# When a gated-delta layer and its expert layer read their raw weights: loads moved into the norm, and waits moved to the first reader

## The chip, the cores and the metric

The kernel runs on one core of a Trainium2 chip. A core has five engines with instruction streams of their own: PE (TensorE, matrix products), ACT (ScalarE), DVE (VectorE), POOL (GpSimd) and SP (SyncE, which here only issues transfers and waits). They meet through semaphores. The metric is the time of one execution on the device in microseconds (us), lower being better; the time of a kernel is the median over its runs.

## The reference

The input is 16 sequences of 512 tokens with 256 channels, in single precision. Two blocks follow one another, each added to its own input after a layer norm:

```
x = x + layernorm(attn(layernorm(x)))
x = x + layernorm(experts(layernorm(x)))
```

`attn` is a gated delta rule with 16 heads: projections to q, k, v with a short causal convolution, a decay `g = -exp(A_log) * softplus(x @ w_a + dt_bias)` for each token and head, a recurrence over the tokens, a gated norm and an output projection. `experts` routes each token to 2 of 8 small experts:

```
V = x @ Wv.T + bv
r = V @ Wg.T + bg ;  c = norm of V @ Wp.T over 8 parts
s = ln(r) * g_r + b_r + sigmoid(alpha) * (ln(c) * g_c + b_c)
w, sel = softmax over the top 2 of s
out = V + sum over sel of w * (silu(V @ W1[e].T + b1[e]) @ W2[e].T + b2[e])
```

## The kernel before

The kernel has three phases, one after the other, parted by a barrier of all engines (`Phase.finish`).

**The norm** (`phase_norm`) takes one sequence after the other through 16 tiles. A tile is loaded by SP (`n_load`, L401), measured on DVE (`n_bn`, L406), normalised on ACT (L430), turned on PE, copied by ACT and stored by SP (`n_store`, L450). The order of the steps is written out by hand in `NORM_ORDER`; the number behind a step's name says how many slots later than its load it is issued. Four buffers hold the tiles, so the load of tile i waits until ACT has read tile i - 4. `loads_later(t)` puts a few other loads on SP's queue at chosen slots. At its end SP stores the scaled output weight (L488) and waits for it.

**The recurrent stage** (`phase_delta`) walks 8 pairs of heads over the 16 sequences, 128 slots in all, in an order that is also written out by hand. Its preamble has two parts. On SP, `load_first` issues the first x and QKV weights, then seven raw weights of the expert layer (L1230): Wv, W1, Wr, bv, b1, the router's rows and alpha. They go into the last tiles of `acc`, the array of 64 tiles that later collects the attention's output; those tiles are written for the first time at step `c_acc0` of sequence 12. On the other engines, `decay_gates` turns the gates into decays and, beside that, multiplies the expert weights with each other (W1 by Wv, Wr by Wv), so that the experts can start from the normalised x. POOL, PE and ACT each wait in it for all seven loads:

```
pool.wait_ge(s_we, ALL_IN)
...
pe.wait_ge(s_we, ALL_IN)
...
act.wait_ge(s_we, ALL_IN)
act.activation(alpha, alpha, ACT.Tanh, scale=0.5).then_inc(s_wa, 1)
act.wait_ge(s_v, 1)
act.activation(az, z, ACT.Abs).then_inc(s_a, 1)
```

The chain of the decays runs from DVE's sum (L1285) over ACT (L1291 to L1297), DVE (L1300, L1302), PE (L1305), DVE, PE (L1322) and ACT (L1326) to a store that SP waits for; the first projection of the stage (L726) stands behind it. The made weights are stored to `w_dram` by ACT (L1344).

**The experts** (`phase_experts`) take the 16 sequences through a third order written by hand, `EXPERT_ORDER`. DVE measures a tile (`x_bn1`, L1533; L1491, L1496), POOL raises the variance to the power -1/2 (`x_rs1`, L1499), DVE makes the shift (L1502), ACT normalises (L1480), PE transposes (L1547), and products with the made weights follow (L1562, L1593), then the values (L1731, with Wv), the biases (L1737, with b2v), the weighted hidden units (L1716, with the mask `spread`) and the output (L1744, with W2). Before its first tile, SP issues five loads (L1452: the made weights, Wv, b2v twice, W2), all on one semaphore, and POOL builds constants and masks (L1460 to L1471). PE and DVE wait there for all five loads and all of POOL's steps:

```
for eng in (pe, dve):
    eng.wait_ge(s_w, 16 * len(loads))
    eng.wait_ge(s_set, n_set[0])
```

Of the kernel before, what the change touches and what calls it, by code (L numbers as in the profile page):

```python
# [29 lines left out]
P = 128  # L30
D = 256
KT = D // P
# [9 lines left out]
NTILE = NB * CH  # L42
# [307 lines left out]
N_LAG = lags_of(NORM_ORDER)  # L350
N_LAGS = max(N_LAG.values())
BUILD = 3


def phase_norm(nc, c, later, x, w_ab, xT_dram, gate_tok, w_out, norm_w, wo_dram, a_log, dt_bias, alog, dtb):

    with Phase(nc) as ctx:
        sb = lambda name, shape, dt=F32: ctx.enter_context(nc.sbuf_tensor(name, shape, dt))
# [11 lines left out]
        s = Steps(nc, ctx)  # L370
        s.series("n_dve", ["n_bn", "n_mv", "n_ve"])

        s_wo, s_ws, s_small = ctx.semaphore("n_wo_in"), ctx.semaphore("n_wo_scaled"), ctx.semaphore("n_small_in")

        def loads_later(t):


            if t == 0:
                sp.dma_start(wab[:], w_ab).then_inc(s.sem("n_wab_in"), 16)
            if t == 2:  # L380
                sp.dma_start(alog[:], a_log.partition_broadcast(P)).then_inc(s_small, 16)
                sp.dma_start(dtb[:], dt_bias.partition_broadcast(P)).then_inc(s_small, 16)
                sp.dma_start(normw[:], norm_w).then_inc(s_wo, 16)
                sp.dma_start(wo[:], w_out.rearrange("n p h d -> p n (h d)")).then_inc(s_wo, 16)
# [104 lines left out]
        for q in range(NX):  # L489
            sp.wait_ge(s.sem(f"n_xT_out{q}"), 16 * NB // NX)  # L490
        sp.wait_ge(s_small, 48)
        ctx.finish()


# [19 lines left out]
def phase_delta(nc, c, a, w_dram, wo_dram, xT_dram, g_dram, gate_tok, acc, alog, dtb):  # L514

    with Phase(nc) as ctx:
# [3 lines left out]
        pe, act, dve, pool, sp = nc.tensor, nc.scalar, nc.vector, nc.gpsimd, nc.sync  # L520
        s = Steps(nc, ctx)
        s_we, s_wp, s_wd, s_wo, s_wa = [ctx.semaphore(n) for n in ("e_in", "e_pe", "e_dve", "e_pool", "e_act")]
        ALL_IN = 16 * 7
        REST = CH - 1
        w_qkv, w_gate = a["w_qkv"], a["w_gate"]

# [531 lines left out]
        def stage_c(i, p):  # L1058
# [75 lines left out]
            def emit(m):  # L1134
# [47 lines left out]
                if (yield f"c_acc{m}"):  # L1182
                    s.need(dve, i, f"c_out{m}")
                    tile = acc[:, bass.ds((i % NB) * CH + m, 1), :].rearrange("p a d -> p (a d)")
                    if isinstance(i, int) and i == NB - 4 and m == 0:
                        dve.wait_ge(s_we, ALL_IN + 16)
                    if isinstance(i, int) and i < NB:
                        ins = dve.tensor_copy(tile, ps_a[m % 2][:, 0:D])
                    else:
                        ins = dve.tensor_tensor(tile, tile, ps_a[m % 2][:, 0:D], ALU.add)  # L1190
                    s.done(ins, f"c_acc{m}")
# [15 lines left out]

        s_out = ctx.semaphore("g_out")

        flat = acc[:, NTILE - 16:NTILE, :].rearrange("p m d -> p (m d)")  # L1210
        n_r = N_R
        part = lambda at, n: flat[:, at:at + KT * n].rearrange("p (k n) -> p k n", k=KT)
        wv, wvn, w1e, bvb = part(0, D), part(512, D), part(1024, E * INNER), part(1536, P)
        wr, bvc, alpha = part(1792, n_r), flat[:, 2048:2048 + KT], flat[:, 2052:2053]
        ew = expert_tiles(flat[:, 2560:2560 + N_EW])

        def load_first():


            load_x(0, 0, 0)  # L1220
            pair = w_qkv[0:1].rearrange("a p n -> p (a n)")
            for j in range(4):
                s.loaded(sp.dma_start(wqkv[:, :, j * P:(j + 1) * P],
                                      pair[:, 0:KT * N_QKV].rearrange("p (k n) -> p k n", k=KT)[:, :, j * P:(j + 1) * P]),
                         f"wqkv_in{j}")
            s.loaded(sp.dma_start(wq[:, KT * N_QKV:], pair[:, KT * N_QKV:]), "tap_in")
            for dst, src in ((wv, a["Wv"]), (w1e, a["W1"]), (wr, a["Wr"]), (bvc, a["bv"]), (ew["b1c"], a["b1"]),
                             (ew["rows"], a["router_rows"].partition_broadcast(P)),
                             (alpha, a["alpha"].partition_broadcast(P))):
                sp.dma_start(dst, src).then_inc(s_we, 16)  # L1230
            load_x(1, 1, 1)
            s.loaded(sp.dma_start(wg[:], w_gate[0:1].rearrange("a p k n -> p (a k) n")), "wg_in")
            s.loaded(sp.dma_start(wo[:], wo_dram[0:1].rearrange("a p h d -> p (a h) d")), "wo_in")
            sp.wait_ge(s_out, 32)
            load_rows(0)
            load_rows(1)
            load_x(2, 2, 0)
            load_rows(2)
            load_x(3, 3, 1)
            load_rows(3)  # L1240
            with sp.Fori(4, NB, 2) as b:
                for par in range(2):
                    load_x(b + par, b + par, par)
                    load_rows(b + par)

        def decay_gates():
# [10 lines left out]
            cross = ps_a  # L1257
            tall = bu

            pool.wait_ge(s_we, ALL_IN)  # L1260
            pool.tensor_copy(bvb, bvc.unsqueeze(2).broadcast_to([P, KT, P])).then_inc(s_wo, 1)
            pe.wait_ge(s_we, ALL_IN)
            for m in range(KT):
                for k in range(KT):
                    ins = pe.transpose(cs[:, m * D + k * P:m * D + (k + 1) * P], wv[:, k, m * P:(m + 1) * P], c["ident"][:])
# [19 lines left out]
            dve.tensor_tensor(by_head(z), by_head(at0), spread(dtb[:]), ALU.add).then_inc(s_v, 1)  # L1285
            dve.wait_ge(s_wp, 1)
            dve.tensor_copy(wvn, cs[:].rearrange("p (m n) -> p m n", m=KT)).then_inc(s_wd, 1)
            act.wait_ge(s_we, ALL_IN)
            act.activation(alpha, alpha, ACT.Tanh, scale=0.5).then_inc(s_wa, 1)
            act.wait_ge(s_v, 1)  # L1290
            act.activation(az, z, ACT.Abs).then_inc(s_a, 1)  # L1291
# [49 lines left out]
            pool.tensor_tensor(rows_e[:, 3, :], rows_e[:, 3, :], rows_e[:, 4, :], ALU.add).then_inc(s_wo, 1)  # L1341
            act.wait_ge(s_wo, 7)
            act.wait_ge(s_wd, n_wd)
            act.dma_start(w_dram, flat[:, 2560:2560 + N_EW]).then_inc(s_we, 16)  # L1344
            act.wait_ge(s_v, 6)
            pe.wait_ge(s_a, 7)
            dve.wait_ge(s_a, 7)
# [12 lines left out]
def build(nc, a, out):  # L1360

    with ExitStack() as ctx:
        sb = lambda name, shape, dt=F32: ctx.enter_context(nc.sbuf_tensor(name, shape, dt))
        xT_dram = nc.dram_tensor("xT_scratch", [NB + 1, P, KT, T], F32).ap()
        g_dram = nc.dram_tensor("g_scratch", [(NIT + 1) * NU, P], F32).ap()
        wo_dram = nc.dram_tensor("wo_scratch", [NP, P, 2, D], F32).ap()
        w_dram = nc.dram_tensor("w_scratch", [P, N_EW], F32).ap()
        acc = sb("acc", [P, NTILE, D])
        c, s_const, n_const, later = make_constants(nc, ctx, sb)
        for eng in (nc.tensor, nc.vector, nc.scalar):  # L1370
            eng.wait_ge(s_const, n_const)
        with ExitStack() as gates:
            gate = lambda name, width: gates.enter_context(nc.sbuf_tensor(name, [P, width], F32))
            gate_tok = [gate(f"gate_tok{k}", NIT * NU + NU) for k in range(2)]
            alog, dtb = gate("g_alog", H), gate("g_dtb", H)
            phase_norm(nc, c, later, a["x"], a["w_ab"], xT_dram, [g[:, 0:NIT * NU] for g in gate_tok], a["w_out"],
                       a["norm_w"], wo_dram, a["A_log"], a["dt_bias"], alog, dtb)
            phase_delta(nc, c, a, w_dram, wo_dram, xT_dram, g_dram, gate_tok, acc, alog, dtb)
        phase_experts(nc, c, a, w_dram, acc, out)


def phase_experts(nc, c, a, w_dram, acc, out):

    with Phase(nc) as ctx:
# [57 lines left out]
            s.series(name, [f"{name}{k}" for k in range(2)])  # L1442


        s_w = ctx.semaphore("e_w_in")
        loads = [(made[:], w_dram), (wv[:], a["Wv"]), (b2v[0:E + 1, :], a["b2v"]), (b2v[HALF:HALF + E + 1, :], a["b2v"]), (w2[:], a["W2"])]
        s_set = ctx.semaphore("e_set_pool")
        n_set = [0]

        def load_weights():  # L1450
            for dst, src in loads:
                sp.dma_start(dst, src).then_inc(s_w, 16)  # L1452

        def build_step(ins):
            ins.then_inc(s_set, 1)
# [100 lines left out]
        def router_products(i, p):  # L1556
            if (yield "q_mm"):
                s.need(pe, i, "x_xT")
                free(pe, i, "q_mm")
                for m in range(CH):  # L1560
                    for k in range(KT):
                        ins = pe.matmul(rb[:, m * NR:(m + 1) * NR], xT[p][:, k, m * P:(m + 1) * P], wrx[:, k, :],  # L1562
# [25 lines left out]
        def hidden(i, p, m):  # L1588
            if (yield f"h_mm{m}"):
                s.need(pe, i, "x_xT")  # L1590
                free(pe, i, f"h_mm{m}")
                for k in range(KT):
                    ins = pe.matmul(hb[m][:], w1x[:, k, m * P:(m + 1) * P], xT[p][:, k, :], start=k == 0,  # L1593
                                    stop=k == KT - 1)
# [15 lines left out]
        def route(i, p):  # L1610
# [41 lines left out]
                       "r_bias")  # L1652
            if (yield "t_max"):
                s.need(dve, i, "r_bias")
                settle(dve, still[:, 8:10])
                for m in range(CH):
                    ins = dve.max(top[:, m, :], score[:, m, :])
# [53 lines left out]
            if (yield "w_mm"):  # L1711
                s.need(pe, i, "w_T")
                free(pe, i, "w_mm")
                for m in range(KT):
                    at = m * HALF
                    ins = pe.matmul(wb[m][:], spread[at:at + E, m * P:(m + 1) * P], weT[at:at + E, :], start=True, stop=True)  # L1716
# [6 lines left out]
        def values(i, p, half):  # L1723
            o = [ob[2 * half + k][:, 0:D] for k in range(2)]
            tok = [slice((2 * half + k) * P, (2 * half + k + 1) * P) for k in range(2)]
            if (yield f"w_V{half}"):
                s.need(pe, i, "x_xT")
                s.need(pe, i - 1, f"o_n{half}")
                for j in range(2):
                    for k in range(KT):  # L1730
                        ins = pe.matmul(o[j], xT[p][:, k, tok[j]], wv[:, k, :], start=k == 0, stop=False)  # L1731
                s.done(ins, f"w_V{half}")
            if (yield f"w_b{half}"):
                s.need(pe, i, "w_T")
                for k in range(2):
                    at, m = k * HALF, 2 * half + k
                    ins = pe.matmul(ob[m][:, 0:D], weT[at:at + E + 1, m * P:(m + 1) * P], b2v[at:at + E + 1, :],  # L1737
# [1 line left out]
                s.done(ins, f"w_b{half}")  # L1739
            if (yield f"w_out{half}"):  # L1740
                s.need(pe, i, "w_hw0", "w_hw1")
                for j in range(2):
                    for k in range(KT):
                        ins = pe.matmul(o[j], hw[p][:, k, tok[j]], w2[:, k, :], start=False, stop=k == KT - 1)  # L1744
# [40 lines left out]
        dve.wait_ge(s_still, 1)  # L1785
        load_weights()
        build_masks()
        for eng in (pe, dve):
            eng.wait_ge(s_w, 16 * len(loads))
            eng.wait_ge(s_set, n_set[0])  # L1790
        for t in range(NB + E_LAGS):
            body(t)

# [46 lines left out]
```

## Time and profile before

| | us |
|---|---|
| median of 3 runs | 4919.47 |
| lowest and highest run | 4919.23, 4924.09 |
| profiled execution, its time | 4924.64 |
| profiled execution, its span | 4923.4 |
| PE busy in the span | 4785.2 |
| DVE, ACT, POOL busy in the span | 4203.2, 3474.7, 3142.9 |

The span runs from the first to the last instruction of the profile. Times inside a trace are counted from its start; the norm ends, and the recurrent stage begins, near 101.7 us, and the experts begin near 4590.4 us. A busy share is an average over the three phases, which have different limits; what a wait is worth is read at its place in the timeline.

### The profile page before, as it was taken

How to read it: one execution, taken by the hardware profiler on the slowest of the kernel's cores; microseconds unless marked ns; L12 is line 12 of the kernel's file. 1: busy time of each engine (PE TensorE's matmuls, PEld its weight loads, DVE VectorE, ACT ScalarE, POOL GpSimd, SP SyncE). 2: the span in 40 equal slices, each digit the busy share in tenths (PEclk: the TensorE clock that was granted, in tenths of full speed). 3: DMA queues.
4: the chain of work that ended last, by engine and by line, in shares of the span. 5: the costliest groups of instructions: out<-in, count | busy, mean ns of one | idle time of the engine just before them, and what ended most of it. 6: DMA issues, size and time to landing. Idle time of an engine off the chain costs nothing. (4 is left out here: it accounts for less than half of the span.)

```text
span 4923.4 us, 149087 instructions
## 1 busy us (share of the span) xinstructions
PE 4785.2 (97%) x44460; PEld 3847.8 (78%) x44460; DVE 4203.2 (85%) x9904; ACT 3474.7 (71%) x10299; POOL 3142.9 (64%) x4494
## 2 busy tenths in 40 slices
PE   7899999999999999999999999999999999999798
PEld 7688887888788887888788887888788878887565
DVE  3788888888888888888888888888888889998576
ACT  4677777777777777777777777777777777777443
POOL 3566666666666666666666666666666666777465
PEclk9999999999999999999999999999999999999898
DMA  5101111011101111011110111011010111111010
GB/s 194 49 34 41 42 34 49 33 39 36 43 34 37 40 33 46 32 39 42 38 40 32 39 41 39 32 39 47 32 40 32 39 41 48 51 53 45 18 39 31
DMA packets 123093, 210.98 MB, mean 43 GB/s; under 512 B 13154, under 2 KB 78836, under 8 KB 122868
## 3 DMA queue, kind: packets, MB, share of 16 engines
q1 hardware_dynamic: 121668, 207.24, 12.2%
q8 instruction: 119, 1.95, 0.2%
q10 hardware_dynamic: 1200, 0.92, 0.1%
q14 instruction: 106, 0.87, 0.1%
HBM read 188.32 MB, written 19.79 MB: 42 GB/s over the span
## 5 line engine op out<-in xcount | busy, mean ns | idle before, releaser
L741 DVE SCALAR_TENSOR_TENSOR cv<-ps_a,wqkv,cv 128x511 f32<-128x511 f32 (+2 forms) x1536 | 1134.5, 745 | 72.9 <-ACT cv L734 35.8
L945 POOL TENSOR_TENSOR bm<-bat,mask 128x256 f16<-128x256 f32 x1536 | 1030.0, 692 | 0.1
L726 PE MATMUL ps_a<-xin,wqkv 128*128 128x512 f32 x2048 | 996.2, 609 | 2.4 <-issue 1.3
L1006 DVE TENSOR_TENSOR tt<-tt,b 128x256 f16<-128x256 f16 x1536 | 640.4, 417 | 164.0 <-PE b L1001 144.9
L940 POOL TENSOR_TENSOR tt<-bat,first 128x512 f16<-128x512 f32 x256 | 297.4, 1162 | 726.9 <-PE b L1027 726.8
L995 ACT ACTIVATE m<-b 128x256 f16<-128x256 f32 x1536 | 581.3, 387 | 217.5 <-PE b L990 207.4
L734 ACT ACTIVATE cv<-ps_a,wqkv 128x512 f32<-128x512 f32 x512 | 351.9, 687 | 498.9 <-PE ps_a L726 498.9
L1048 ACT CAST tt<-bu 128x256 f16<-128x256 f32 x1536 | 573.6, 373 | 101.9 <-PE bu L1043 83.9
L1180 PE MATMUL ps_a<-wout,yT 128*128 128x256 f32 x2048 | 561.0, 397 | 0.5 <-ACT yT L1174 0.5
L726 PEld LDWEIGHTS ps_a<-xin,wqkv 128*128 128x128 f32 x2048 | 350.1, 191 | 250.8 <-issue 250.7
L873 PE MATMUL ps_b<-wgate,xin 128*128 128x256 f32 x2048 | 503.0, 389 | 0.3 <-DVE ss L827 0.3
L1001 PEld LDWEIGHTS b<-m,tt 128*128 128x128 f16 x6144 | 351.7, 98 | 120.3 <-issue 72.7
L922 DVE SCALAR_TENSOR_TENSOR bat<-ps_a,w,dec 128x256 f32<-128x256 f32 x1024 | 434.7, 476 | 5.7 <-issue 0.4
L1043 PE MATMUL bu<-tt,m 128*128 128x64 f16 x6144 | 431.8, 193 | 0.9 <-ACT tt L1048 0.8
L990 PE MATMUL b<-tt,bm 128*128 128x64 f16 x6144 | 424.1, 194 | 7.9 <-DVE tt L1006 5.4
L1001 PE MATMUL b<-m,tt 128*128 128x64 f16 x6144 | 426.0, 193 | 1.7 <-ACT tt L1048 0.7
L990 PEld LDWEIGHTS b<-tt,bm 128*128 128x128 f16 x6144 | 317.4, 98 | 118.3 <-issue 56.6
L873 PEld LDWEIGHTS ps_b<-wgate,xin 128*128 128x128 f32 x2048 | 370.0, 191 | 40.5 <-DVE ss L827 0.5
L1180 PEld LDWEIGHTS ps_a<-wout,yT 128*128 128x128 f32 x2048 | 361.9, 192 | 34.3 <-ACT yT L1174 0.7
L1116 PE MATMUL co<-uu,bat 128*128 128x128 f32 x2048 | 387.6, 281 | 0.0
L1151 POOL TENSOR_TENSOR rms<-rms,minus_half 128x2 f32<-128x2 f32 x512 | 359.3, 702 | 40.0
L1043 PEld LDWEIGHTS bu<-tt,m 128*128 128x128 f16 x6144 | 336.8, 98 | 42.9 <-ACT m L995 0.9
(230 smaller groups left out, 12064.8 us busy)
## 6 DMA issues: line engine op xcount, KB each, us to landing
xin<-xT_scratch SPq DMA_DIRECT2D x128, 512.0 KB, 3.3
grow<-g_scratch SPq DMA_DIRECT2D x128, 512.0 KB, 4.1
gam<-g_scratch SPq DMA_DIRECT2D x256, 96.0 KB, 2.8
n_x<-in_x SPq DMA_DIRECT2D x16, 512.0 KB, 3.7
xT_scratch<-n_xT SPq DMA_DIRECT2D x16, 512.0 KB, 2.6
out_y<-e_yo SPq DMA_DIRECT2D x16, 512.0 KB, 2.7
gate_tok<-in_x SPq DMA_DIRECT2D x56, 128.0 KB, 2.6
wqkv<-in_w_qkv SPq DMA_DIRECT2D x32, 128.0 KB, 2.9
```

Of the source, the lines that this page charges most:

```text
L726: ins = pe.matmul(ps[:], wqkv[:, k, j * P:(j + 1) * P], xin[p][:, k, :], start=k == 0, stop=k == KT - 1)
L741: s.done(dve.scalar_tensor_tensor(y[:, r:], ps[:, 0:T - r], tap[:, j, TAPS - 1 - r:TAPS - r], y[:, r:], ALU.mult, ALU.add), f"a_tap{j}{r}")
L873: ins = pe.matmul(ps_b[:, m * 2 * DV:(m + 1) * 2 * DV], xin[p][:, k, t], wg[:, k, :], start=k == 0, stop=k == KT - 1)
L922: ins = dve.scalar_tensor_tensor(bat[:, p:p + 2, u, :], ps[:, n * 2 * P:(n + 1) * 2 * P] .rearrange("p (q t) -> p q t", q=2), col(w1[p], u ...
L945: s.done(pool.tensor_tensor(half_of(bm[:, l, units(g), :], l, 1), half_of(bt[:, units(g), :], l, 1), half_of(c["mask"][:, l, :].unsqueeze( ...
L990: ins = pe.matmul(half_bank(bank, l)[:, k], bm[:, l, u, :], half_of(tt[:, 0], l, 0)[:, u], start=True, stop=True)
L995: s.done(act.mul(half_of(m1[:, l, units(g), :], l, 0), half_bank(bank, l), -1.0), f"b_Me{l}{g}")
L1001: ins = pe.matmul(half_bank(bank, l)[:, k], tt[:, 1, u, :], half_of(m1[:, l], l, 0)[:, u], start=True, stop=True)
L1006: s.done(dve.tensor_tensor(even, even, half_bank(bank, l), ALU.add), f"b_Ve{l}{g}")
L1043: ins = pe.matmul(half_bank(bu, l)[:, k], m1[:, l, u, :], half_of(tt[:, 1], l, 1)[:, u], start=True, stop=True)
L1048: s.done(act.copy(half_of(tt[:, 1, units(g), :], l, 1), half_bank(bu, l)), f"b_Ue{l}{g}")
L1180: ins = pe.matmul(ps_a[m % 2][:, 0:D], yT[:, h, :], wo[:, h, :], start=h == 0, stop=h == 1)
```

## The change

The seven raw loads leave `load_first`. They are issued by SP in the norm, in slot 8 of `loads_later`, ahead of that slot's tile load, on a semaphore of their own, which SP waits for at the end of the norm. The three waits in `decay_gates` go, since the barrier between the phases stands behind SP's wait. The places in `acc` are the same; a helper, `raw_weights`, gives both phases the same views. In the experts the loads get four semaphores, and the common wait of PE and DVE ahead of the first tile goes; for the first tile, each step that reads a loaded weight or a mask waits for it itself.

```diff
+WEIGHTS_AT = 8
+def raw_weights(acc):
+    flat = acc[:, NTILE - 16:NTILE, :].rearrange("p m d -> p (m d)")
+    part = lambda at, n: flat[:, at:at + KT * n].rearrange("p (k n) -> p k n", k=KT)
+    made = flat[:, 2560:2560 + N_EW]
+    return (part(0, D), part(512, D), part(1024, E * INNER), part(1536, P), part(1792, N_R), flat[:, 2048:2048 + KT],
+            flat[:, 2052:2053], expert_tiles(made), made)
...
+            if t == WEIGHTS_AT:
+                wv, _, w1e, _, wr, bvc, alpha, ew, _ = raw_weights(acc)
+                for dst, src in ((wv, a["Wv"]), (w1e, a["W1"]), (wr, a["Wr"]), (bvc, a["bv"]), (ew["b1c"], a["b1"]),
+                                 (ew["rows"], a["router_rows"].partition_broadcast(P)),
+                                 (alpha, a["alpha"].partition_broadcast(P))):
+                    sp.dma_start(dst, src).then_inc(s_raw, 16)
...
         sp.wait_ge(s_small, 48)
+        sp.wait_ge(s_raw, 16 * 7)
...
-                        dve.wait_ge(s_we, ALL_IN + 16)
+                        dve.wait_ge(s_we, 16)
...
-            for dst, src in ((wv, a["Wv"]), (w1e, a["W1"]), (wr, a["Wr"]), (bvc, a["bv"]), (ew["b1c"], a["b1"]),
-                             (ew["rows"], a["router_rows"].partition_broadcast(P)),
-                             (alpha, a["alpha"].partition_broadcast(P))):
-                sp.dma_start(dst, src).then_inc(s_we, 16)
...
-            pool.wait_ge(s_we, ALL_IN)
...
-            pe.wait_ge(s_we, ALL_IN)
...
-            act.wait_ge(s_we, ALL_IN)
...
-        s_w = ctx.semaphore("e_w_in")
+        s_w = {name: ctx.semaphore(f"e_{name}_in") for name in ("made", "wv", "b2v", "w2")}
...
             if (yield "q_mm"):
+                if i == 0:
+                    pe.wait_ge(s_w["made"], 16)
...
             if (yield f"h_mm{m}"):
+                if i == 0:
+                    pe.wait_ge(s_w["made"], 16)
...
             if (yield "t_max"):
+                if i == 0:
+                    dve.wait_ge(s_set, n_set[0])
...
             if (yield "w_mm"):
+                if i == 0:
+                    pe.wait_ge(s_set, n_set[0])
...
             if (yield f"w_V{half}"):
+                if i == 0:
+                    pe.wait_ge(s_w["wv"], 16)
...
             if (yield f"w_b{half}"):
+                if i == 0:
+                    pe.wait_ge(s_w["b2v"], 32)
...
             if (yield f"w_out{half}"):
+                if i == 0:
+                    pe.wait_ge(s_w["w2"], 16)
...
-        for eng in (pe, dve):
-            eng.wait_ge(s_w, 16 * len(loads))
-            eng.wait_ge(s_set, n_set[0])
```

## Rows read from the trace of the kernel before

**Rows 1.** The page: its head and the busy time of each engine.
```profile
span 4923.4 us, 149087 instructions
...
PE 4785.2 (97%) x44460; PEld 3847.8 (78%) x44460; DVE 4203.2 (85%) x9904; ACT 3474.7 (71%) x10299; POOL 3142.9 (64%) x4494
```
**Rows 2.** Waits, 0 to 160 us: waiter <- what ended it: us, times, longest.
```profile
ACT acc L1289 <- DMA acc<-in_alpha: 20.0, 1, 20.0
...
PE cs L1265 <- DMA acc<-in_alpha: 14.5, 1, 14.5
```
**Rows 3.** Timeline, 100 to 135 us: start, duration, engine, line [idle before].
```profile
101.70 1.23 DVE L1285 TENSOR_TENSOR tinv<-gate_tok,g_dtb 128x1024 f32<-128x1024 f32 x1 [3.45 <-PEq L109]
...
104.58 0.43 SPq L1230 DMA_DIRECT2D acc<-in_Wv  x1
...
107.42 0.43 SPq L1230 DMA_DIRECT2D acc<-in_alpha  x1
...
112.32 1.11 PE L1265 MATMUL cs<-ident,acc 128*128 128x128 f32 x4 [14.45 <-DMA acc<-in_alpha]
...
112.40 1.04 ACT L1291 ACTIVATE tinv<-tinv 128x1024 f32<-128x1024 f32 x1
...
120.60 1.98 PE L1305 MATMUL b<-tinv,upper 128*128 128x512 f32 x4 [0.22 <-DVE tinv L1302]
...
125.47 3.67 PE L726 MATMUL ps_a<-xin,wqkv 128*128 128x512 f32 x8 [1.26 <-issue]
```
**Rows 4.** Timeline at the start of the experts, 4583.5 to 4602 us.
```profile
4590.46 0.07 DVE L1784 MEMSET e_still<- 128x16 f32 x1 [1.70 <-PEq L109]
...
4593.42 0.40 POOL L1471 TENSOR_SCALAR_AFFINE_SELECT e_spread<-e_spread 8x256 f32<-8x256 f32 x1
4595.09 1.41 DVE L1533 BATCH_NORM_STATS2 e_stats<-acc 128x6 f32<-128x256 f32 x4 [4.56 <-DMA e_w<-in_W]
...
4597.00 0.17 DVE L1496 TENSOR_SCALAR e_rstd<-e_mv 128x4 f32<-128x4 f32 x1
4597.33 1.02 POOL L1499 TENSOR_TENSOR e_rstd<-e_rstd,minus_half 128x4 f32<-128x4 f32 x1 [3.51 <-DVE e_rstd L1496]
4598.38 0.16 DVE L1502 SCALAR_TENSOR_TENSOR e_shift<-e_mv,e_rstd 128x4 f32<-128x4 f32 x1 [1.21 <-POOL e_rstd L1499]
...
4598.58 2.07 ACT L1480 ACTIVATE e_xf<-acc,e_shift,e_rstd 128x256 f32<-128x256 f32 x4 [11.46 <-DVE e_shift L1502]
...
4600.80 1.51 PE L1547 MATMUL e_t<-ident,e_xf 128*128 128x128 f32 x6 [12.50 <-ACT e_xf L1480]
```
**Rows 5.** Windows: length, busy time (instructions) by engine, granted clock, DMA share, GB/s.
```profile
132.00:149.25 17.25, 8.85 (x19) 4.39 (x20) 7.89 (x16) 5.79 (x14) 5.75 (x9) 0.51 0.10 30
...
4634.25:4641.25 7.00, 7.00 (x23) 5.99 (x23) 3.24 (x17) 1.57 (x3) 2.67 (x3) 0.52 0.00 0
```
**Rows 6.** DMA issues, 100 to 126 us: count, size, us to landing.
```profile
wout<-wo_scratch SPq DMA_DIRECT2D x1, 256.0 KB, 6.0
```
**Rows 7.** Timeline of the norm, 28 to 46 us: SP, DVE and POOL.
```profile
31.20 0.34 SPq L450 DMA_DIRECT2D xT_scratch<-n_xT  x1
...
33.16 0.33 SPq L401 DMA_DIRECT2D n_x<-in_x  x1
...
44.37 1.39 DVE L406 BATCH_NORM_STATS2 n_stats<-n_x 128x6 f32<-128x256 f32 x4
44.53 0.70 POOL L391 TENSOR_SCALAR n_wo<-n_wo,n_normw 128x512 f32<-128x512 f32 x1
```
**Rows 8.** DMA issues, 0 to 160 us: the norm's loads of x and of the output weight.
```profile
n_x<-in_x SPq DMA_DIRECT2D x16, 512.0 KB, 3.7
...
n_wo<-in_w_out SPq DMA_DIRECT2D x1, 2048.0 KB, 12.4
```
**Rows 9.** The chain that ended last, 4600 to 4690 us: start, duration, piece.
```profile
4636.26 5.88 PE e_ob L1744 x16
...
4673.75 3.50 PE e_ob L1744 x16
```

More of the change, by code:

```diff
@@ L352, with phase_norm @@
 BUILD = 3
-def phase_norm(nc, c, later, x, w_ab, xT_dram, gate_tok, w_out, norm_w, wo_dram, a_log, dt_bias, alog, dtb):
+WEIGHTS_AT = 8
[5 more added lines that the diff above has]
+            flat[:, 2052:2053], expert_tiles(made), made)
+def phase_norm(nc, c, later, x, w_ab, xT_dram, gate_tok, w_out, norm_w, wo_dram, a_log, dt_bias, alog, dtb, acc, a):
     with Phase(nc) as ctx:
@@ L371, in phase_norm @@
         s.series("n_dve", ["n_bn", "n_mv", "n_ve"])
+        s_raw = ctx.semaphore("n_raw_in")
         s_wo, s_ws, s_small = ctx.semaphore("n_wo_in"), ctx.semaphore("n_wo_scaled"), ctx.semaphore("n_small_in")
@@ L522, in phase_delta @@
         s_we, s_wp, s_wd, s_wo, s_wa = [ctx.semaphore(n) for n in ("e_in", "e_pe", "e_dve", "e_pool", "e_act")]
-        ALL_IN = 16 * 7
         REST = CH - 1
@@ L1208, in phase_delta @@
         s_out = ctx.semaphore("g_out")
-        flat = acc[:, NTILE - 16:NTILE, :].rearrange("p m d -> p (m d)")
         n_r = N_R
[L1212 to L1215, printed above, removed]
+        wv, wvn, w1e, bvb, wr, bvc, alpha, ew, made = raw_weights(acc)
         def load_first():
@@ L1343, in decay_gates @@
             act.wait_ge(s_wd, n_wd)
-            act.dma_start(w_dram, flat[:, 2560:2560 + N_EW]).then_inc(s_we, 16)
+            act.dma_start(w_dram, made).then_inc(s_we, 16)
             act.wait_ge(s_v, 6)
@@ L1376, in build @@
             phase_norm(nc, c, later, a["x"], a["w_ab"], xT_dram, [g[:, 0:NIT * NU] for g in gate_tok], a["w_out"],
-                       a["norm_w"], wo_dram, a["A_log"], a["dt_bias"], alog, dtb)
+                       a["norm_w"], wo_dram, a["A_log"], a["dt_bias"], alog, dtb, acc, a)
             phase_delta(nc, c, a, w_dram, wo_dram, xT_dram, g_dram, gate_tok, acc, alog, dtb)
@@ L1442, in phase_experts @@
             s.series(name, [f"{name}{k}" for k in range(2)])
-        s_w = ctx.semaphore("e_w_in")
-        loads = [(made[:], w_dram), (wv[:], a["Wv"]), (b2v[0:E + 1, :], a["b2v"]), (b2v[HALF:HALF + E + 1, :], a["b2v"]), (w2[:], a["W2"])]
+        s_w = {name: ctx.semaphore(f"e_{name}_in") for name in ("made", "wv", "b2v", "w2")}
+        loads = [("made", made[:], w_dram), ("wv", wv[:], a["Wv"]), ("b2v", b2v[0:E + 1, :], a["b2v"]),
+                 ("b2v", b2v[HALF:HALF + E + 1, :], a["b2v"]), ("w2", w2[:], a["W2"])]
         s_set = ctx.semaphore("e_set_pool")
@@ L1450, in load_weights @@
         def load_weights():
-            for dst, src in loads:
-                sp.dma_start(dst, src).then_inc(s_w, 16)
+            for name, dst, src in loads:
+                sp.dma_start(dst, src).then_inc(s_w[name], 16)
         def build_step(ins):
```

## The prediction

> **What bounds the kernel now.** I read the page first: TensorE is busy 97% of a span of 4923.4 us [rows 1]. Almost all of that is the long recurrent stage, which the change doesn't touch, so whatever the change is worth must lie in the two places where TensorE stands still: the step from the norm into the recurrent stage and the step from there into the experts. Next I read the waits of the first 160 us. ACT waits 20.0 us and PE 14.5 us for one DMA, the load of alpha, which is the last of seven raw expert weights [rows 2]. Then the timeline of that place shows when each engine could have begun: DVE starts the phase at 101.70, SP issues the seven loads from 104.58 on, and PE and ACT come only at 112.3 [rows 3]. The timeline at the start of the experts, read the same way, shows DVE idle 4.56 us for the last weight (W2), and behind it POOL, ACT and PE in a single chain [rows 4]. Last I read the clock by windows, because a start after idle time is a start at half rate [rows 5].
>
> **The front: the wait in decay_gates.** The idle times of 20.0 and 14.5 us are not the gain, since the engines had nothing to do before the phase began at 101.70. Three chains leave that point.
> - ACT and DVE: ACT's first long step (L1291) reads what DVE's L1285 writes. L1285 ends at 101.70 + 1.23 = 102.93 in both kernels; with 0.04 us to hand it over (in the experts DVE's L1502 ends at 4598.54 and ACT's L1480 starts at 4598.58 [rows 4]) L1291 starts at 102.97. It started at 112.40 [rows 3]. That is 9.43 us earlier, and Exp, Ln and DVE's two steps follow as they did.
> - PE: its transposes (L1265) move from 112.32 to about 101.8, 10.5 us. Before PE's next meeting point with the other chain (L1305) it sat idle 0.22 us for DVE [rows 3], so it was early by that; after the change it is early by 0.22 + (10.5 - 9.4) = 1.3 us. It doesn't become the bound.
> - The loads that the first projection needs (x and the QKV weights) are issued ahead of 104.58. Priced with the slowest landing of this stretch, 6.0 us [rows 6], they are in by 110.6. The projection (L726) starts at 125.47 - 9.43 = 116.0, so they stay hidden with 5 us to spare.
> So ACT and DVE's chain decides, and the front gains **9.43 us**. Everything behind it (the store of the decays, the rows that SP reads back, the first slots) hangs on this chain and moves with it. SP's seven issues leave this place, 107.42 + 0.43 - 104.58 = 3.3 us of SP; the loads behind them come earlier by that, but SP's next stop is the decay store, so this is worth nothing by itself.
>
> **The loads in the norm.** At slot 8 SP gets seven issues of 0.43 us with 0.04 between them, 3.3 us as above. SP is free from 31.54 (its store of tile 3) and issues the load of tile 8 at 33.16, when ACT has released the buffer [rows 7]. The seven hold it until 31.6 + 3.3 = 34.9, so that load is 1.7 us late. A load of x lands 3.7 us after its issue [rows 8], so at 38.6 where it was 36.9; DVE reads tile 8 at 44.37 [rows 7]. The cover is 7.5 us before and 5.8 us after, and it holds for landings of up to 9.5 us. Cost: nothing; were the cover gone, each microsecond past it would delay the norm by one. At the norm's end SP waits once more, behind its wait for the scaled output weight, and one more semaphore is cleared. No row shows a wait that is met at once: it lies between nothing and one SP issue, 0.43 us [rows 3]. I take 0.05, near the lower end, since the gap between two issues is 0.04.
>
> **The experts.** DVE no longer stands from its memset (4590.53) to 4595.09 [rows 4]; its first step starts at about 4590.56, 4.53 us earlier, and it hands the variance (L1496) to POOL at 4597.17 - 4.53 = 4592.64. But POOL is still building the masks: the last one (L1471) runs from 4593.42 to 4593.82, and POOL was idle 3.51 us from then to its power step at 4597.33 [rows 4]. The power step can therefore start at 4593.90 at the earliest, so the gain is **3.43 us** and not 4.53: what is late next is POOL's mask building, which the change leaves ahead of POOL's first step. ACT's normalisation and PE's transposes (4600.80) follow rigidly.
> A mask step beside DVE's work isn't seen in the experts before. Bounds: no stretch at all, or full exclusion, by which the masks end later by the time of DVE's steps (4597.17 - 4595.09 = 2.08 us) and the gain falls to 1.35. In the norm DVE's statistics run beside a POOL step of 0.70 us and take 1.39 us, where the same step alone took 1.41 [rows 4, 7]; so I take no stretch. The Trainium skill (SBUF — State Buffer, Who interferes with whom) speaks a little against this: DVE and GpSimd lock each other out where DVE has two SBUF inputs or runs in a two-port mode, and L1496 may be such a step. By that the gain would be some 0.2 us less, an estimate from the 0.17 us of L1496; no run here shows the pair.
> The eleven new waits (ten on PE, one on DVE) are met when they are reached: the last weight is in by 4595.09, and PE's first reader stands behind its transposes, which begin at 4600.80 - 3.43 = 4597.4 [rows 4]. Between nothing and 11 x 0.04 = 0.44 us; I take 0.05, since most stand behind other waits.
>
> **The sum.** 9.43 + 3.43 - 0.05 - 0.05 = 12.8 us. The profiled execution took 4924.64 us (1.2 us around its span), so it would be 4911.8. It stands 5.2 us above the median of the runs, 4919.47, and is like the slowest of them (4924.09). Nothing that was cut hangs on that difference, so for the median I forecast 4919.47 - 12.8 = **4906.7 us**, 0.26% faster. About 0.2% (9.8 us, that is 4909.6) is what a measurement of this kernel can tell from no change, so the forecast lies just past the edge.
>
> **Rivals.**
> 1. The clock moves the result. After each of the two starts TensorE's granted clock is at its lower level (1.2 GHz) for stretches: 17.25 us at 0.51 with 8.85 us of PE work in the front, 7.00 us at 0.52 with PE busy throughout in the experts [rows 5]. The second costs about half of 7.00, 3.4 us; in it the output product (L1744) takes 5.88 us against 3.50 at full clock [rows 9]. Where such a stretch falls depends on when PE idles and starts, which the change shifts by 9.4 us in the front and shortens in the experts (PE idle 12.5 us [rows 4], then about 9.1). If one fewer falls on full work, the time is 4906.7 - 3.4 = 4903.3; if one more does, 4910.1, no change that can be told. For it: the runs of before already differ by 4.9 us. Against a large effect: hundreds of PE-bound slots are the same. The Trainium skill (TensorE: Matmul & The Clock Gate, What's actually happening) says that the chip judges activity in periods that don't start with the kernel, so the same work can meet it differently from run to run; that would widen the result and not move its middle.
> 2. The masks or a small wait eat the experts' part: with the full exclusion above 4906.7 + 2.1 = 4908.8, with the whole of the 3.43 lost 4910.1.
> 3. The front doesn't pay: something else that ran during the wait becomes the bound, so that only the experts gain: 4919.47 - 3.4 = 4916.1. Against it: each input of the first steps is in at 102 or lands by 110.6.
> 4. Slower: SP's seven loads make the load of tile 8 so late that the norm slips. It decides from a landing past 44.37: even the longest landing of the front, 12.4 us for 2 MB [rows 8], gives 34.9 + 12.4 = 47.3, a slip of 2.9 us and 4909.6 in all. To lose what is won it must land 22.3 us after its issue, at 57.2; to be slower by 0.2% 32.1 us after, which gives 4929.3. Nothing in the profile is near.
>
> **How the numbers follow.** The forecast with the clock about as before (4905 to 4909.5) has 0.60. The clock's help (4901 to 4905) has 0.13, its harm or the masks' (4909.6 to 4914) 0.20, the front unpaid 0.03, the slip 0.04. So faster 0.73, no change 0.23, slower 0.04. The range 4902 to 4912 leaves out the last two cases and the outer ends of the second and third, some 0.15.
>
> **What would show it.** In the profile after: no wait for alpha in decay_gates; L1291 at about 103.0 and the first projection at 116.0; the seven issues at 31.6 in the norm, tile 8's load at 34.9 and the phase behind the norm still at 101.7; in the experts POOL's power step (L1499) directly behind the last mask, with no idle time between, and PE's transposes 3.4 us nearer to the phase's begin. I am wrong if the phase begins later than 101.8, if the first projection waits for a load, if the masks end late, or if the low-clock stretches change by more than one.

## The result, and the profile after

| | before | changed |
|---|---|---|
| median, us (21 runs each, same comparison) | 4922.97 | 4913.41 |
| lowest, highest | 4914.22, 4929.07 | 4904.51, 4919.74 |
| profiled execution, its time | 4924.64 | 4912.48 |

The ratio is 0.9982, with a 95% interval of 0.9975 to 0.9989: faster by 0.18%, 8.8 us, where 12.8 us were forecast. The median of 4913.41 lies 1.4 us above the range. Note the left column: over 21 runs the kernel before has a median 3.5 us above that of its first three.

The page of the changed kernel: the span is 12.2 us shorter, and PE is busy 2.9 us longer for the same instructions [rows 1].

```profile
span 4911.2 us, 149095 instructions
...
PE 4788.1 (97%) x44460; PEld 3850.4 (78%) x44460; DVE 4199.8 (86%) x9904; ACT 3471.4 (71%) x10299; POOL 3138.4 (64%) x4494
```

Its waits from 0 to 160 us. Nobody waits for alpha any more [rows 2]; PE and ACT stand only for the barrier ahead of the phase.

```profile
ACT acc L1295 <- PEq L109: 9.5, 1, 9.5
...
PE cs L1272 <- PEq L109: 4.0, 1, 4.0
```

The timeline of its norm answers to [rows 7]. The seven issues run from 30.88 to 34.53, the load of tile 8 comes at 34.58, some two microseconds late (the profile's norm runs 0.7 us ahead of the earlier one, so it was due at 32.5), and DVE reads that tile at 43.66, in its old rhythm.

```profile
30.88 0.43 SPq L396 DMA_DIRECT2D acc<-in_Wv  x1
...
34.10 0.43 SPq L396 DMA_DIRECT2D acc<-in_alpha  x1
...
34.58 0.43 SPq L418 DMA_DIRECT2D n_x<-in_x  x1
...
43.66 1.39 DVE L423 BATCH_NORM_STATS2 n_stats<-n_x 128x6 f32<-128x256 f32 x4
```

The timeline of its front answers to [rows 3].

```profile
101.11 0.40 POOL L1269 COPY acc<-acc 128x256 f32<-128x256 f32 x1 [19.12 <-POOLq L109]
...
101.14 1.45 DVE L1292 TENSOR_TENSOR tinv<-gate_tok,g_dtb 128x1024 f32<-128x1024 f32 x1 [3.60 <-PEq L109]
...
102.62 1.06 ACT L1297 ACTIVATE tinv<-tinv 128x1024 f32<-128x1024 f32 x1 [1.30 <-DVE tinv L1292]
...
110.99 3.71 PE L1311 MATMUL b<-tinv,upper 128*128 128x512 f32 x4
...
115.60 0.60 ACT L1332 ACTIVATE vtok<-b 128x512 f32<-128x512 f32 x1 [7.41 <-PE b L1328]
...
117.42 3.67 PE L743 MATMUL ps_a<-xin,wqkv 128*128 128x512 f32 x8 [0.86 <-issue]
```

From DVE's sum to the first projection it takes 117.42 - 101.14 = 16.28 us where it took 125.47 - 101.70 = 23.77: 7.5 us won, not 9.4. Two things differ from a mere shift. DVE's sum lasts 1.45 us instead of 1.23, with POOL's copy beside it. And the decay products (L1311) last 3.71 us instead of 1.98, so ACT's first eviction comes 115.60 - 110.99 = 4.61 us after their start; in the kernel before that was 3.05 us.

The timeline of its experts' start answers to [rows 4].

```profile
4577.75 0.52 POOL L1467 MEMSET e_we<- 128x512 f32 x1 [4.81 <-POOLq L109]
...
4580.80 0.39 POOL L1478 TENSOR_SCALAR_AFFINE_SELECT e_spread<-e_spread 8x256 f32<-8x256 f32 x1
4581.27 1.02 POOL L1506 TENSOR_TENSOR e_rstd<-e_rstd,minus_half 128x4 f32<-128x4 f32 x1
...
4584.65 1.97 PE L1554 MATMUL e_t<-ident,e_xf 128*128 128x128 f32 x8 [8.98 <-ACT e_xf L1487]
```

The power step stands directly behind the last mask, as forecast, and PE's transposes begin 6.90 us after the phase's first POOL step, where they began 10.42 us after it. But from these transposes to the first value products the changed kernel takes 28.11 us, the kernel before 23.74. First the kernel before, whose transposes begin at 4600.80 [rows 4], then the changed one:

```profile
4624.54 3.62 PE L1731 MATMUL e_ob<-e_wv,e_xT 128*128 128x256 f32 x16
...
4612.76 3.62 PE L1748 MATMUL e_ob<-e_wv,e_xT 128*128 128x256 f32 x16
```

In the changed kernel the windows show a mean granted clock of 0.70 over this stretch; between the two levels, 0.5 (1.2 GHz) and 1.0, that is the lower one for some 60% of it.

```profile
4584.60:4612.90 28.30, 20.68 (x73) 13.19 (x74) 12.87 (x71) 10.56 (x21) 14.86 (x6) 0.70 0.00 1
```

So the profile says: 7.5 and 3.5 us won where the change was made, some 4 us lost behind the second place, and 4.6 us fewer in the untouched 4460 us between. Were the losses the change's doing, or chance? The experiments ask that.

### The profile page after: what moved, and what is told of

Same layout as the page of the kernel before. It is cut to its first block and busy times, and to the rows that moved or that the text cites. A ratio compares the mean times of both kernels' runs of the same rounds, so it can differ in the third digit from the quotient of the medians.

```text
span 4911.2 us, 149095 instructions
## 1 busy us (share of the span) xinstructions
PE 4788.1 (97%) x44460; PEld 3850.4 (78%) x44460; DVE 4199.8 (86%) x9904; ACT 3471.4 (71%) x10299; POOL 3138.4 (64%) x4494
```

## Experiments

Theory A: both waits pay in full, and the rest is chance of TensorE's clock. Theory B: the earlier starts are themselves given back, since PE now does the first work at the low clock. The first four kernels ran on one chip, with 28 runs of the kernel before beside them (median 4924.85).

**e1, the loads alone.** The diff up to the experts; the experts as before.

```diff
-        s_w = {name: ctx.semaphore(f"e_{name}_in") for name in ("made", "wv", "b2v", "w2")}
+        s_w = ctx.semaphore("e_w_in")
...
+        for eng in (pe, dve):
+            eng.wait_ge(s_w, 16 * len(loads))
+            eng.wait_ge(s_set, n_set[0])
```

> Only the seven raw loads move into the norm; the experts keep their common wait for all loads and masks. Theory A (both waits pay in full, the missing 3 to 4 us of the change are chance): 9.4 us under the kernel before, ratio 0.9981. Theory B (the earlier starts are given back by TensorE's low clock: in the front the decay products run at 1.2 GHz, in the experts the first tiles do): 7.5 us under before, ratio 0.9985, and PE from the phase's start (DVE's first sum) to the first projection takes 16.3 us against 23.8 before and 14.3 by A.

Measured: 4914.44 us (11 runs), ratio 0.9978 [0.9969, 0.9987], 10.4 us under. The front took 16.28 us, as B had it. The time lies nearer to A's, but its interval holds both forecasts (0.9981 and 0.9985) and decides nothing. Its first value products came 28.06 us after the transposes, although here the experts are those of before: that loss isn't the change's.

**e2, the experts' waits alone.** The kernel before with the diff in the experts only.

```diff
-        for eng in (pe, dve):
-            eng.wait_ge(s_w, 16 * len(loads))
-            eng.wait_ge(s_set, n_set[0])
```

> Only the experts' waits move to the first reader; the raw loads stay in the preamble of the recurrent stage. Theory A: 3.4 us under before, ratio 0.9993. Theory B: the power step starts 3.4 us earlier, but the time from PE's first transpose to the first tile's value products, 23.9 us before, grows by about as much (28.3 us in the changed kernel's profile), so the total is within 1 us of before, ratio 1.0000.

Measured: 4920.05 us (11 runs), ratio 0.9991 [0.9982, 1.0000], 4.8 us under, as A had it, though the interval reaches B. The transposes come 6.90 us after the begin, the value products 27.50 us behind them, which is near B's 28.3; e1 and e4 show the same length with the experts of before.

**e3 and e4, the changed kernel and the kernel before once more, unchanged.**

> The changed kernel once more, for a second profile of the same program. Theory A: the low-clock stretches fall elsewhere; the front may take 14.3 us instead of 16.3, and the experts from PE's first transpose to their end 322.6 us as before the change instead of 326.6; time about 12.8 us under before, ratio 0.9974. Theory B: again 16.3 us in the front and about 326 us in the experts; ratio 0.9982.

> The kernel before once more, for a second profile of the same program: ratio 1.0000. Theory A: the front's decay products may run at the low clock here too (before: DVE's first sum to the first projection 23.8 us, then up to 25.6) and the experts from PE's first transpose to their end may take up to 326 us. Theory B: 23.8 us and 322.6 us again, to a few tenths.

Measured: e3 4908.23 us (6 runs), ratio 0.9967 [0.9955, 0.9979]; e4 4922.97 us (11 runs), ratio 0.9997 [0.9988, 1.0006]. The second comparison gave 15 to 17 us where the first had given 8.8. e4's profile is the answer to the question above. This is its front, the same program as [rows 3]:

```profile
101.19 1.23 DVE L1285 TENSOR_TENSOR tinv<-gate_tok,g_dtb 128x1024 f32<-128x1024 f32 x1 [3.49 <-PEq L109]
...
111.34 1.04 ACT L1291 ACTIVATE tinv<-tinv 128x1024 f32<-128x1024 f32 x1
...
120.90 3.71 PE L1305 MATMUL b<-tinv,upper 128*128 128x512 f32 x4
...
125.51 0.60 ACT L1326 ACTIVATE vtok<-b 128x512 f32<-128x512 f32 x1 [8.61 <-PE b L1322]
...
127.33 3.24 PE L726 MATMUL ps_a<-xin,wqkv 128*128 128x512 f32 x7 [0.82 <-issue]
```

The kernel before has the slow decay products too: 3.71 us for them, 125.51 - 120.90 = 4.61 us to the eviction, and 26.14 us for the whole front. In e2, with the same front, the products took 1.93 us and the eviction came 2.75 us after their start:

```profile
119.36 1.93 PE L1305 MATMUL b<-tinv,upper 128*128 128x512 f32 x4
...
122.11 0.60 ACT L1326 ACTIVATE vtok<-b 128x512 f32<-128x512 f32 x1 [5.69 <-PE b L1322]
```

And e4 took 27.61 us from the transposes to the value products. So the 23.74 us of the first profile were the lucky draw, and the changed kernel's 28.11 the ordinary one.

**e5, the low clock taken out of the experts' start.** The changed kernel with products on PE that nobody reads, into columns of a PSUM bank that the kernel never uses. This and the next three ran on a second chip, with 29 runs of the kernel before (median 4925.44).

```diff
+        def warm(n):
+            for k in range(n):
+                pe.matmul(ob[3][:, D:2 * D], c["ident"][:], acc[:, k, :], start=True, stop=True)
...
         load_weights()
+        warm(7)
         build_masks()
...
                 s.done(ins, "q_mm")
+                if isinstance(i, int) and i < 2:
+                    warm(3)
```

> The changed kernel with products whose result nobody reads, in unused columns of a PSUM bank: seven ahead of the first tile's transposes in the experts, three behind the router products of tiles 0 and 1. Clock theory (the experts' start scatters because TensorE runs its first tiles at 1.2 GHz): from the first tile's transposes to its value products 26.7 to 28.1 us in the changed kernel's profiles become 24 us or less, the time 3 to 4 us under e8. Rival (that stretch is set by ACT, DVE and POOL, whose steps do not know the clock): 26.7 to 28.1 us again and a time within 1 us of e8, or over it by the products' own time.

Measured: 4909.89 us (7 runs), ratio 0.9969 [0.9957, 0.9980]. In e8, the changed kernel beside it, PE's timeline reads

```profile
4589.70 1.97 PE L1555 MATMUL e_t<-ident,e_xf 128*128 128x128 f32 x8 [8.99 <-ACT e_xf L1488]
...
4600.42 1.94 PE L1555 MATMUL e_t<-ident,e_xf 128*128 128x128 f32 x8 [2.26 <-issue]
...
4617.64 3.62 PE L1749 MATMUL e_ob<-e_wv,e_xT 128*128 128x256 f32 x16
```

and in e5

```profile
4583.26 5.72 PE L1463 MATMUL e_ob<-acc,ident 128*128 128x256 f32 x14 [2.12 <-PEq L109]
4590.11 1.09 PE L1558 MATMUL e_t<-ident,e_xf 128*128 128x128 f32 x8 [1.14 <-ACT e_xf L1491]
...
4598.37 1.06 PE L1558 MATMUL e_t<-ident,e_xf 128*128 128x128 f32 x8 [0.92 <-issue]
...
4611.56 3.62 PE L1754 MATMUL e_ob<-e_wv,e_xT 128*128 128x256 f32 x16
```

The same eight transposes take half the time, and the value products come 21.45 us after the first of them instead of 27.94. The mean granted clock over this stretch is 1.00 in e5 and 0.70 in e8; in the kernel before, whose stretch took 23.74 us, it was 0.87, and in e3 (26.74 us) 0.77. The clock theory of that stretch is shown: its length follows PE's rate. In the mean of the runs e5 is 3.1 us under e8, with a standard error (the scatter to be expected of such a difference) of 2.0. So about half of the 6.5 us is seen in the total, and the runs of e5 alone exclude neither nothing nor the whole.

**e6, the two waits on POOL.** The masks are built after slot 1, and POOL's copy waits for DVE's sum.

```diff
-        build_masks()
         for t in range(NB + E_LAGS):
             body(t)
+            if t == 1:
+                build_masks()
...
+            pool.wait_ge(s_v, 1)
             pool.tensor_copy(bvb, bvc.unsqueeze(2).broadcast_to([P, KT, P])).then_inc(s_wo, 1)
```

> The changed kernel with POOL's masks built behind the first tile's power step, and with POOL's copy of the bias in the preamble of the recurrent stage waiting for DVE's sum. If the masks are what the power step waits for, it starts 2.4 us after the experts' begin instead of 3.52; if POOL's copy blocks DVE's sum, that sum takes 1.23 us again instead of 1.45 and ACT's first long step starts 1.27 us behind it instead of 1.48. Together 1.3 us under e8. Rival: the masks then stand before the second tile's power step and the gain is given back there.

Measured: 4913.91 us (11 runs), ratio 0.9980 [0.9971, 0.9989], the same as e8. Both local expectations came true: the sum takes 1.23 us again with POOL's copy behind it, and the transposes start 4588.37 - 4582.66 = 5.71 us after the experts' first load instead of 6.90.

```profile
101.35 1.23 DVE L1293 TENSOR_TENSOR tinv<-gate_tok,g_dtb 128x1024 f32<-128x1024 f32 x1 [3.65 <-PEq L109]
...
102.64 0.40 POOL L1270 COPY acc<-acc 128x256 f32<-128x256 f32 x1 [20.48 <-DVE tinv L1293]
...
4582.66 0.33 SPq L1460 DMA_DIRECT2D e_made<-w_scratch  x1
...
4588.37 1.97 PE L1555 MATMUL e_t<-ident,e_xf 128*128 128x128 f32 x8 [7.79 <-ACT e_xf L1488]
...
4589.00 0.40 POOL L1479 TENSOR_SCALAR_AFFINE_SELECT e_spread<-e_spread 8x256 f32<-8x256 f32 x1
4589.48 1.02 POOL L1507 TENSOR_TENSOR e_rstd<-e_rstd,minus_half 128x4 f32<-128x4 f32 x1
```

The rival is there as well: the second tile's power step now stands directly behind the last mask. Of an effect of 1.3 us the total can say nothing.

**e7, e5 and e6 joined, with six unread products ahead of the experts instead of seven, and five at the norm's end.**

```diff
+        for k in range(5):
+            pe.matmul(turn[0][0][:, 0:D], c["ident"][:], xT[0][:, 0, 0:D], start=True, stop=True)
         for k in later:
             pass
```

> e5 and e6 joined, and five products that nobody reads on PE at the norm's end. Clock theory: the front's decay products run at full clock more often, 2.75 to 3.05 us from the first of them to the first turned row instead of 4.07 to 4.61; 5 to 7 us under e8 in all. Rival: 1.3 us as e6.

Measured: 4912.07 us (11 runs), ratio 0.9975 [0.9966, 0.9984], 1.8 us under e8 in the mean, with a standard error of 1.7: nearer to the rival's 1.3 than to the 5 to 7 us of the clock theory, although the value products come 21.46 us after the transposes. The products at the norm's end were a miss: the recurrent stage began at 102.56 instead of 101.34, and its decay products were slow all the same (4.67 us to the eviction).

**e8, the changed kernel a third time.**

> The changed kernel a third time. Chance: a ratio to the kernel before between 0.9967 and 0.9982, near 0.9974, and a front of 15.6 to 16.3 us from DVE's sum to the first projection; if the change lost something by itself, 0.9982 again.

Measured: 4914.49 us (11 runs), ratio 0.9975 [0.9966, 0.9984]; front 15.61 us.

**e9, e7 without the products at the norm's end,** and **e10 and e11, the two kernels once more**, on a third chip beside 20 runs of the kernel before (median 4923.51).

> e7 without the products at the norm's end, which had moved the begin of the recurrent stage from 101.3 to 102.6 us: begin at 101.3 again, PE's transposes 5.7 us after the experts' first load and the first value products 21.5 us behind them. Clock theory: 5 to 8 us under e10. Rival (the low clock comes back later in the experts and takes it): within 2 us of e10.

> The changed kernel a fourth time: 11.5 us under the kernel before in the mean of the runs, from 8 to 15 us, front 15.6 to 16.3 us from DVE's sum to the first projection, PE's transposes 6.90 us after the experts' begin.

> The kernel before a third time, for its profile: ratio 1.0000, a front of 22.9 to 26.1 us, PE's transposes 10.2 to 10.4 us after the experts' begin. If the first profile's front, 23.8 us, was the rule, within 0.3 us of it.

Measured: e9 4907.94 us (6 runs), ratio 0.9970 [0.9958, 0.9982]; e10 4913.63 us (9 runs), ratio 0.9980 [0.9970, 0.9990]; e11 4926.36 us (11 runs), ratio 1.0003 [0.9994, 1.0012]. In e9 the stage began at 101.50 and the value products came 21.45 us after the transposes. Its mean is 4.1 us under e10's, with a standard error of 2.5, between what the clock theory (5 to 8) and its rival (within 2) had. Its interval lies below the kernel before, but it is not shown to beat the changed kernel. e5, e7 and e9 together lie 2.8 us under the changed kernels beside them, with a standard error of 1.3: less than the 6.5 us that their profiles show in the experts' start. e7 pays 1.2 us at the norm's end; what takes the rest is not shown.

The steps of these profiles, in us, each worked out as above (the begin of the experts is POOL's first step there; e6, e7 and e9, whose POOL steps stand elsewhere, are left out):

| profile | sum to first projection | of it: to ACT's step | products to eviction | experts' begin to transposes | on to value products |
|---|---|---|---|---|---|
| before | 23.77 | 10.70 | 3.05 | 10.42 | 23.74 |
| e4 (before) | 26.14 | 10.15 | 4.61 | 10.24 | 27.61 |
| e11 (before) | 24.26 | 10.09 | 4.16 | 10.43 | 27.42 |
| e2 (old front) | 22.93 | 9.87 | 2.75 | 6.90 | 27.50 |
| e1 (new front) | 16.28 | 1.48 | 4.61 | 10.34 | 28.06 |
| changed | 16.28 | 1.48 | 4.61 | 6.90 | 28.11 |
| e3 (changed) | 15.59 | 1.48 | 4.07 | 6.90 | 26.74 |
| e8 (changed) | 15.61 | 1.48 | 4.10 | 6.90 | 27.94 |
| e10 (changed) | 15.30 | 1.49 | 3.78 | 6.91 | 26.78 |
| e5 (warm) | 16.18 | 1.48 | 4.68 | 6.89 | 21.45 |

Read down the columns of numbers. The second and the fourth fall with the change and hardly scatter; they are the two waits. The fifth scatters in both kernels, with no clear step between old and new. The third scatters in both as well, but 3.05 us or less stands only in two of the four old fronts and in none of the six new ones; the means are 3.6 and 4.3 us. So in the experts theory B is not borne out: the fifth column has means of 26.7 us behind the old wait and 27.4 behind the new one (e5 apart), where B wanted some 4 us between them. For the front it is not excluded that the earlier start makes slow products more frequent, at a price of some 0.7 us.

The old front takes 24.3 us in the mean of four, the new one 15.9 in the mean of six: 8.4 us. The experts' begin takes 10.36 against 6.90: 3.5 us. Together 11.9 us.

All runs of the four comparisons taken together, 47 of the changed kernel (mean 4912.6) and 120 of the kernel before (mean 4924.1, e4 and e11 among them), differ by 11.5 us: ratio 0.9977. If every run were independent, the standard error would be 0.7. But the four differences, 8.8, 16.2 (with e4 counted to the kernel before), 11.2 and 11.5 us, lie further apart than that allows; the four by themselves give a mean of 11.9 with a standard error of 1.5. Why the second lies so high is not shown. Within that error the two places account for the whole.

## Why the prediction was wrong

**The level.** The step that failed is the last of the sum: "Nothing that was cut hangs on that difference, so for the median I forecast 4919.47 - 12.8". The difference was that between a profiled execution of 4924.64 and a median of three runs. Those runs scatter with a standard deviation of 4.0 us, and the kernel's mean over 120 runs is 4924.1; the median of three lay 4.6 us under it, and the profiled execution, which I set aside, lay on it. Of the 6.7 us between the forecast of 4906.7 and the 4913.41 measured, 3.5 are this level (4922.97 - 4919.47) and the rest is the gain. On the profiled execution's time the sum gave 4911.8, 1.6 us from the 4913.41 measured; that is partly luck, since this one execution happened to lie within a microsecond of the mean. The range was made of cases of the change and held nothing for the level.

**The gain of the first comparison**, 8.8 us against 12.8, is for about 1 us a term that was mis-sized (below) and for the most part scatter: the same comparison, made three times more on three chips, gave 15 to 17, 11.2 and 11.5 us. Rival 1, to which I gave 0.13 and 0.20 on its two sides, is how the result moves. My argument against it, that hundreds of slots bound by PE are the same, missed that each of the seven changes of head pair in those slots may or may not bring a stretch at the low clock; in windows of 3 us the profiles show five to seven of them, with PE busy throughout. In the experts the price can be read: from the first value products to the end e8 takes 298.5 us at a mean granted clock of 0.92 and e10 291.8 at 0.94, and PE is busy 259.3 and 252.6 us for the same 1209 products, so that the whole difference of 6.7 us is PE's rate. That the differences between the four comparisons are all of this kind is argued, not shown.

**The front's term** was mis-sized: 9.43 us forecast, 8.4 measured, and the first projection came 15.3 to 16.3 us after the sum where the forecast has 125.47 - 9.43 - 101.70 = 14.3. Its first part, the time to ACT's step, I took from one trace, in which alpha landed latest of four (10.70 against a mean of 10.20 us): 0.5 us. DVE's sum, which I held to be 1.23 us "in both kernels", takes 1.45, since POOL's copy now runs beside it instead of 10 us later: 0.2 us, which e6 gave back. The Trainium skill (SBUF — State Buffer, Who interferes with whom), which I had weighed for the masks only, says that a DVE step with two SBUF inputs and a POOL step that reads SBUF lock each other out. Here the trace agrees that they hinder each other, 1.45 us beside the copy and 1.23 without it, though these 0.22 us are only part of the copy's 0.40. The rest, 0.3 us, lies behind ACT's step: the stretch from the products to the eviction is 0.7 us longer in the mean of the new fronts, the way to the products 0.3 us shorter.

PE was forecast to be 1.3 us early at the decay products. In e3, e5, e8 and e10 it waits there 0.9 to 1.8 us for DVE. In the first profile of the changed kernel and in e1 it is itself the last by 0.2 us (L1311 starts at 110.99, DVE's step L1308 ends at 109.56 + 1.23 = 110.79): its products ahead of them run slower there, 1.11 us for L1289 against 0.64 in the kernel before (L1282).

**What held.** The norm hid the loads: the stage begins at 101.1 to 101.5 us with the loads in the norm (e7 with its products at the norm's end apart) and at 101.0 to 101.8 without. The first projection waits for no load. The new waits cost nothing that can be seen. The experts' term was right, 3.43 us forecast and 3.5 measured, for the reason given: the masks are what is late next, and the power step starts behind them without idle time; the masks did not stretch beside DVE (0.39 to 0.41 us each, also the one beside which L1503 begins). None of rivals 2 to 4 came.

## What to carry to other kernels

A wait that starts a phase is worth the time until the next-latest input of the chain behind it, and that chain has to be followed engine by engine; here it gave 8.4 us of a 20 us idle time and 3.5 of 4.6. For a change of a quarter per cent, first learn the scatter: three runs and one profile give neither the level nor the usual length of a stretch whose rate depends on the clock, and a second profile of the same unchanged program tells more than a second reading of the first. A stretch won in a profile is not yet won in the time: of 6.5 us in the experts' start, the runs show about 3. When an engine is let start earlier, look at what now runs beside it.

## What was unexpected of the hardware

The granted clock in the profile can stand at 1.00 over a stretch at the lower level. In the changed kernel's front the windows give 1.00,

```profile
101.00:117.40 16.40, 14.40 (x44) 10.42 (x45) 7.63 (x13) 6.91 (x9) 1.75 (x7) 1.00 0.42 131
```

while its decay products take 3.71 us, against 1.93 in e2 for the same instructions: half rate by their own durations. In e10 the same stretch shows 0.89. The column is silent at the start of a trace: in every profile here it says 1.00 from 0 to 100 us, although PE's eight transposes in the norm (L455 of the changed kernel) take 1.97 us, the duration of the experts' eight in e8 at 0.50 (1.09 in e5 at 1.00). The first lower value comes only between 104 and 133 us, and a 1.00 ahead of it is no reading. There the duration of a known product is the surer one. Seven unread products ahead of the experts, 5.72 us of PE in time that was idle, and three behind the router products of each of the first two tiles held the experts' start at full rate, 1.00 over 21.45 us; five at the norm's end did nothing for the decay products ten microseconds later.
